# Selection by counting for the first row tile too, in a fused two-layer transformer kernel

**Profiler page.** The page is one execution under the profiler, slowest core; times in us unless marked ns, Lnnn a source line. Parts: engine busy times, 40 slices in busy tenths (PEclk is TensorE's granted clock), DMA queues, the critical chain, the costliest instruction groups (busy, mean ns, idle before and its releaser), DMA issues. The chain is left out here.

```text
span 4473.0 us, 71395 instructions
## 1 busy us (share of the span) xinstructions
PE 3736.4 (84%) x22928; PEld 3069.4 (69%) x22928; DVE 3304.4 (74%) x8998; ACT 2454.3 (55%) x5244; POOL 1532.7 (34%) x3759
## 2 busy tenths in 40 slices
PE   2378998998678898999867888899976799989997
PEld 1267777777556777777755777778764677777886
DVE  5977778884587788888378777888828777888851
ACT  0256567664256666676225666666623566676642
POOL 2254334431244443332114444433212543344210
PEclk8567778667767777776666777667766677786677
DMA  3000000000000000000000000000000000000000
GB/s 104 1 1 4 4 4 4 1 2 5 3 4 1 4 4 4 4 3 1 5 3 4 4 4 3 2 4 2 2 6 3 1 4 4 4 4 1 2 2 3
DMA packets 23915, 24.87 MB, mean 6 GB/s; under 512 B 6278, under 2 KB 22679, under 8 KB 23450
## 3 DMA queue, kind: packets, MB, share of 16 engines
q1 hardware_dynamic: 13198, 12.11, 0.9%
q10 hardware_dynamic: 10252, 7.38, 0.6%
HBM read 15.30 MB, written 4.19 MB: 4 GB/s over the span
## 5 line engine op out<-in xcount | busy, mean ns | idle before, releaser
L698 PEld LDWEIGHTS ps_o<-v,probs 128*128 128x128 f32 x4608 | 770.4, 254 | 205.7 <-ACT probs L897 135.0
L698 PE MATMUL ps_o<-v,probs 128*128 128x17 f32 x4608 | 800.4, 312 | 132.2 <-ACT probs L897 110.0
L889 ACT ACTIVATE signs<-scores,limit 128x256 bf16<-128x256 f32 (+6 forms) x896 | 743.4, 830 | 265.0 <-POOL limit L1038 109.9
L897 ACT ACTIVATE probs<-ring 128x512 f32<-128x512 f32 (+3 forms) x768 | 373.4, 486 | 746.5 <-PE ring L677 712.4
L1216 DVE MAX8 tops<-rest 128x8 f32<-128x256 f32 (+6 forms) x896 | 741.9, 828 | 30.9
L1038 POOL TENSOR_SCALAR limit<-sums,step_size,limit 128x1 f32<-128x1 f32 x448 | 201.5, 450 | 1250.1 <-ACT signs L889 1250.1
L676 PE MATMUL ring<-qT,kT 128*128 128x128 bf16 x2304 | 430.6, 266 | 117.1 <-issue 109.9
L677 PE MATMUL ring<-identb,drop 128*128 128x128 bf16 x2304 | 434.7, 268 | 0.0
L1165 DVE TENSOR_SCALAR_CACHE_REDUCE scores<-sring 128x512 f32<-128x512 f32 (+3 forms) x768 | 401.1, 545 | 41.3 <-PE sring L650 38.1
L676 PEld LDWEIGHTS ring<-qT,kT 128*128 128x128 bf16 x2304 | 285.4, 124 | 181.2 <-issue 163.1
L889 ACT ACTIVATE signs<-scores,first_limit 128x256 bf16<-128x256 f32 (+6 forms) x448 | 371.1, 828 | 64.8 <-DVE scores L1165 14.8
(11 more groups left out here) (193 smaller groups left out, 7180.6 us busy)
## 6 DMA issues: line engine op xcount, KB each, us to landing
w<-in_W ACTq DMA_DIRECT2D x2, 2048.0 KB, 11.1
X<-in_x SPq DMA_DIRECT2D x32, 128.0 KB, 2.1
out<-X SPq DMA_DIRECT2D x32, 128.0 KB, 1.7
down_rows<-in_W_con ACTq DMA_DIRECT2D x1, 1024.0 KB, 5.7
up_rows<-in_W_expT SPq DMA_DIRECT2D x1, 1024.0 KB, 11.4
w_qkv<-in_WqkvT SPq DMA_DIRECT2D x1, 768.0 KB
down_tree<-in_down_tree ACTq DMA_DIRECT2D x1, 512.0 KB
up_tree<-in_up_tree SPq DMA_DIRECT2D x1, 512.0 KB
```

The source lines that it names most:

```text
L698: last = nc.tensor.matmul(ps_o[:, h, :], probs[:, pv[0] % NP, j * P:(j + 1) * P], k["v0"][:, kt, h, :], start=(kt == 0), stop=(kt == t))
L889: nc.scalar.activation(signs[:, 0:width], scores[:, n % NS, 0:width], ACT.Sign, bias=at, scale=-1.0, accum_out=sums[:, n % NR, j:j + 1]).t ...
L897: nc.scalar.activation(probs[:, ex[0] % NP, 0:cw], ps[:, 0:cw], ACT.Exp, scale=1.0 / SCALE)\
```

**Timings so far.**

- time, median of 3 runs (lowest to highest): 4473.59 us (4465.28 to 4477.45)
- profiled execution, its own time: 4474.75 us
- its span, core 0: 4473.0 us
- mean granted TensorE clock, share of full speed: 0.712
- TensorE matmuls busy: 3736.4 us (84%)
- VectorE busy: 3304.4 us (74%)
- ScalarE busy: 2454.3 us (55%)
- GpSimd busy: 1532.7 us (34%)
- one count on ScalarE (L889), mean of all widths: 830 ns
- one correction of a limit on GpSimd (L1038), mean: 450 ns

**Reference program.**

```python
scores = (einsum(qh_re, kt_re) + einsum(qh_im, kt_im)) / math.sqrt(dh)
scores = where(tril, scores * exp(log_decay), -inf)
attn = softmax(scores)
kk = ceil(0.0487 * N)                       # 50 of 1024
thresh = top_k(attn, kk).values[..., -1:]
masked = attn * (attn >= thresh)
attn = masked / maximum(masked.sum(-1), 1e-9)
x = x + einsum(attn, v) @ Wo                # then LN, butterfly MLP, linear attention, experts
```

**Change tried.** The special case of tile 0 in the selection is removed: its heads count, correct and pick as those of the other tiles. For that the last stage of the query and key preparation (its spread stage, number 5, with the matmuls of stage 4 that feed it) also runs for tile 0. The table of the guess gets two more columns: for rows of up to 50 keys (TOPK) a fixed first limit far below all visible scores, with a step of zero, and for every row its own middle of the rank in place of one constant per tile. The tile of the picked values gets a seventeenth element, set once to half the mask, so that the threshold never falls below it.

```diff
 def qstages_at(n, own):
-    return [(q, t)] if own and q is not None and 0 <= t < T and (q, t) != (QSTAGES - 1, 0) else []
+    return [(q, t)] if own and q is not None and 0 <= t < T else []
 def limit_tables():
-    return np.stack([mid * SCALE, -SCALE / (2 * slope)], 1).astype(np.float32)
+    short = np.arange(N) < TOPK
+    above_row = np.where(short, np.arange(N) + 1, AIM)
+    middle = (np.arange(N) // P + 1) * P / 2 - above_row
+    return np.stack([np.where(short, 0, mid * SCALE), np.where(short, 0, -SCALE / (2 * slope)), np.where(short, MASK / 2, 0),
+                     -middle], 1).astype(np.float32)
...
-        pick = sb("pick", [P, WINDOW])
+        pick = sb("pick", [P, WINDOW + 1])
...
 # counts_in
-                    if head is not None and H <= head < HEADS]
+                    if head is not None and 0 <= head < HEADS]
 # TensorE: q_last, and the slot loop
-                        elif q == 4 and t > 0:
+                        elif q == 4:
...
-                        if own and H <= n + 1 < HEADS:
+                        if own and 0 <= n + 1 < HEADS:
                             count_far(n + 1)
 # ScalarE: count
-                            act.wait_ge(s["guess_ready"], n // H)
+                            act.wait_ge(s["guess_ready"], n // H + 1)
 # GpSimd: qstage 5, correct
-                            pool.wait_ge(s["form_ready"], t)
+                            pool.wait_ge(s["form_ready"], t + 1)
-    ...first_limit[:, half, :], spread[:, :], k["guess"][:, t, 0:1], 1.0, ALU.mult, ALU.mult))
+    ...first_limit[:, half, :], spread[:, :], k["guess"][:, t, 0:1], k["guess"][:, t, 2:3], ALU.mult, ALU.add))
-    ...rank[:, r:r + 1], at, 0.5, -aim(t) / 2, ALU.mult, ALU.add))
+    ...rank[:, r:r + 1], at, k["root"][:, 0:1], k["guess"][:, t, 3:4], ALU.mult, ALU.add))
 # VectorE: once, ahead of the slots
+                    if not older:
+                        nc.vector.memset(pick[:, WINDOW:WINDOW + 1], MASK / 2).then_inc(s["floor_set"], 1)
+                        dve.wait_ge(s["floor_set"], 1)
 # VectorE: select
-                        if t == 0:
-                            dve.wait_ge(s["copied"], copied_upto(n))
-                            largest(n, link, ROUNDS)
-                            link(nc.vector.tensor_scalar(thr[:, 0:1], tops[:, TOPK - 1:TOPK], MASK / 2, None, ALU.max))
-                        else:
-                            dve.wait_ge(s["limit_set"], counted_upto(n, COUNTS - 1))
-                            ...
+                        dve.wait_ge(s["limit_set"], counted_upto(n, COUNTS - 1))
+                        ...
-                            link(nc.vector.scalar_tensor_tensor(pick[:, :], k["place"][:, :], ...
+                        link(nc.vector.scalar_tensor_tensor(pick[:, 0:WINDOW], k["place"][:, :], ...
                         link(nc.vector.max(thr[:, :], pick[:, :]))
 # VectorE: the slot loop
-                        if own and H <= n < HEADS:
+                        if own and 0 <= n < HEADS:
                             fetch_far(n)
...
-            "guess": sb("guess", [P, T, 2]), "gram": sb("gram", [P, H, DH], BF16),
+            "guess": sb("guess", [P, T, 4]), "gram": sb("gram", [P, H, DH], BF16),
```

More of the change, by code:

```diff
@@ L1007, in qstage @@
                                 nc.gpsimd.tensor_scalar(step[:, i, :], spread[:, :], k["guess"][:, t, 1:2], part, ALU.mult, ALU.mult)
-                            link(nc.gpsimd.tensor_scalar(first_limit[:, half, :], spread[:, :], k["guess"][:, t, 0:1], 1.0, ALU.mult, ALU.mult))
+                            link(nc.gpsimd.tensor_scalar(first_limit[:, half, :], spread[:, :], k["guess"][:, t, 0:1], k["guess"][:, t, 2:3], ALU.mult, ALU.add))
                             link(nc.gpsimd.tensor_scalar(spread[:, :], spread[:, :], 0.0, -MASK, ALU.is_equal, ALU.mult))
@@ L1040, in correct @@
                         else:
-                            link(nc.gpsimd.tensor_scalar(rank[:, r:r + 1], at, 0.5, -aim(t) / 2, ALU.mult, ALU.add))
+                            link(nc.gpsimd.tensor_scalar(rank[:, r:r + 1], at, k["root"][:, 0:1], k["guess"][:, t, 3:4], ALU.mult, ALU.add))
                             nc.gpsimd.tensor_scalar(far[:, r:r + 1], rank[:, r:r + 1], rank[:, r:r + 1], FAR, ALU.mult, ALU.is_gt)\
@@ L1199, in select @@
                         sc, left = scores[:, n % NS, 0:width], rest[:, 0:width]
-                        if t == 0:
-                            dve.wait_ge(s["copied"], copied_upto(n))
-                            largest(n, link, ROUNDS)
-                            link(nc.vector.tensor_scalar(thr[:, 0:1], tops[:, TOPK - 1:TOPK], MASK / 2, None, ALU.max))
-                        else:
-                            dve.wait_ge(s["limit_set"], counted_upto(n, COUNTS - 1))
-                            steps[0] += 1
[L1209 to L1212, removed]
-                            dve.wait_ge(s["dve_step"], steps[0])
[L1214 to L1238, removed]
@@ new lines, in select @@
+                        dve.wait_ge(s["limit_set"], counted_upto(n, COUNTS - 1))
+                        steps[0] += 1
+                        nc.vector.scalar_tensor_tensor(left, sc, limit[:, r, 2:3], sc, ALU.is_gt, ALU.subtract, reverse1=True)\
+                          .then_inc(s["dve_step"], 1)
+                        dve.wait_ge(s["drained"], far_item[0])
+                        off_by = dve.value_load(far_rows[0:1, r:r + 1].bitcast(mybir.dt.int32))
+                        dve.wait_ge(s["dve_step"], steps[0])
@@ new lines, in select, with redo_link @@
+                        for i in range(0, WINDOW, 8):
+                            steps[0] += 1
+                            nc.vector.max(tops[:, i:i + 8], left).then_inc(s["dve_step"], 1)
+                            if i + 8 < WINDOW:
+                                dve.wait_ge(s["dve_step"], steps[0])
+                                link(nc.vector.match_replace(out=left, in_to_replace=tops[:, i:i + 8], in_values=left, imm_value=TAKEN))
+                        with dve.If(off_by > 0):
+                            dve.sem_clear(s["redo_step"])
+                            dve.wait_ge(s["dve_step"], steps[0])
+                            redo = [0]
+                            def redo_link(ins):
+                                redo[0] += 1
+                                ins.then_inc(s["redo_step"], 1)
+                                dve.wait_ge(s["redo_step"], redo[0])
+                            largest(n, redo_link, ROUNDS)
+                            redo_link(nc.vector.tensor_copy(tops[:, 0:WINDOW], tops[:, TOPK - 1:TOPK].broadcast_to([P, WINDOW])))
+                            redo_link(nc.vector.memset(rank[:, r:r + 1], -float(N)))
@@ L1239, in select @@
+                        dve.wait_ge(s["dve_step"], steps[0])
+                        link(nc.vector.scalar_tensor_tensor(pick[:, 0:WINDOW], k["place"][:, :], rank[:, r:r + 1], tops[:, 0:WINDOW],
+                                                            ALU.is_lt, ALU.subtract, reverse1=True))
+                        link(nc.vector.max(thr[:, :], pick[:, :]))
                         if n >= NM:
@@ L1387, in program @@
                  "neg_ready", "drop_ready", "exped", "pv_done", "o_ready", "low_ready", "low_exped", "feat_sum", "feat_ready",
-                 "x3_ready", "gated", "out_ready", "pool_step", "dve_step", "redo_step"]
+                 "x3_ready", "gated", "out_ready", "pool_step", "dve_step", "redo_step", "floor_set"]
         sems = {"x_loaded": [ctx.enter_context(nc.semaphore(f"x_loaded{t}")) for t in range(T)],
```

**Effect.** The edit hardly moved the run time (-0.24%).

The changed kernel takes 4459.17 us (median of 10 runs, 4455.43 to 4461.23) against 4469.44 us for the kernel before in 10 runs: a ratio of 0.9976, 95% interval 0.9967 to 0.9985. That is faster by about 10 us, or 0.24%.

A forecast was written before the change was run, and what follows sets the result against it. VectorE was taken to set the pace in tile 0, until TensorE's older work binds in later batches. Gains of about 29 us in batch 0 and 18 us in each other sum to 83 us: 4392, rounded to 4398 us, range 4350 to 4448.

The forecast's parts named there:

- three ScalarE counts and five GpSimd operations per head, which overlap: Tile 0's heads, work added: these operations run beside other work, with no cost of their own given per head.
- the 2.6 us of a head: Tile 0, 128 keys: estimated time of a head selecting by counting, against 5.0 us of VectorE time now.
- a head at 3.23 us: A head selecting by counting at 256 keys passes in 3.23 us copy to copy, everything included; basis for 128 keys.
- the work removed from VectorE: Tile 0, per head: two MAX8 and one replacement stay of seven and six; some 2.4 us go, 39 us per batch.
- lead-in: Chain ahead of a batch's first head: matmuls, VectorE and GpSimd operations, three counts; 10 us in batch 0, 5 us in others.
- only the first nine or ten heads of a later batch gain: Batches 1 to 3, tile 0: only these heads precede the TensorE-bound part; 23 - 5, about 18 us gained each.
- The fallback: Guesses for rows of 50 to 128 keys miss the window; seven rounds repeat, 4.27 us more per head, about 4590 us.
- every GpSimd operation there at about 0.45 us: Chain ahead of the first head: about nine GpSimd operations of some 0.45 us.

**Why the prediction was wrong.**

- **Main cause.** The shorter selection did give VectorE its time back, but the counts that it needs cost nearly all of it again. With only three rounds on VectorE for tile 0 and no counts at all, the kernel took 4364.4 us, 105 us less than the kernel before; with the counts it takes 4459.2 us. The largest part of these 95 us that a run singled out is waiting on ScalarE. In tile 0 it now counts each head three times, and ahead of the second and third counts it waits until GpSimd has corrected the limit: 89.1 us of idle time over 64 heads, in which the exponentials, copies and GELUs behind the count in ScalarE's order stand still. With the second and third counts taking the first limit instead, so that they don't wait, and all operations kept, the kernel fell from 4449.8 us to 4405.1 us (both without the test for counts that miss the window of 16, which costs some 9 us). That is 45 us, or 42 us when each is set against the kernel before as it ran beside it. With VectorE relieved of its wait for the limit but ScalarE's waits kept it stayed at 4438.0 us. So for this part what counts is that ScalarE stands still, not that the limit comes late for VectorE.
- **The step that failed: "three ScalarE counts and five GpSimd operations per head, which overlap".** They were given no cost beyond the 2.6 us of a head. Measured, they cost 95 us of the 105 us that the shorter selection earns. About 9 us of that is the test for a missed window, 42 to 45 us the wait for the corrections, and 41 to 45 us the rest. By the profiles of the kernel without these waits and of the one without counts, 21 us of the rest lie in tile 0's heads (54.8 against 51.6 us in batch 0, 86 to 88 against 80 to 81 us in the others) and 7 us ahead of the first head. So the counts' own 77.0 us on ScalarE, the corrections' time in GpSimd's order and VectorE's wait together are worth little more than 20 us there; how they share it was not separated. What is left of the rest these two profiles cannot place, as the profiled execution without counts took 4379.0 us, 15 us more than the median of its runs.
- **The step that gave a false price: a head at 3.23 us.** That was one undisturbed slot of tile 1. All of tile 1's 16 heads took 77.3 us in the same batch, 4.8 us each, as its other slots carry stages of the layers behind and the preparation of the next tile as well. A correction that falls into that preparation waits for it: one first count ended at 139.64 us, GpSimd was busy until 143.63 us with five operations of the preparation, and the next count began at 145.47 us. Tile 0 came to 67.4 / 16 = 4.2 us per head in batch 0, not the 2.6 us that were estimated, and to 99.3 / 16 = 6.2 us in batch 1.
- **What held: the work removed from VectorE.** 2.4 us per head was forecast, and 153.8 us / 64 = 2.40 us was measured. What it earns by itself held too: 39 us in batch 0 and 23 us in each later batch were forecast, before the lead-in; with the later rounds left out and no counts, tile 0's heads took 39.0 us less in batch 0 (90.6 to 51.6 us) and 19 to 20 us less in the others (100.4 to 81.4 us in batch 1).
- **The idea that only the first nine or ten heads of a later batch gain,** as TensorE's older work limits the others, is borne out without counts: in batch 1 the first nine heads took 42.2 us in place of 61.4 us, and the other seven 39.2 us in place of 39.0 us. With the counts the first nine gained only 10.0 us, and the other seven, where no change was forecast, took 47.9 us, 8.9 us more than before. So the counts cost as much in the part that was thought safe as in the part that was to gain. Without the waits for the corrections (and without the test for a missed window) the two parts took 45.0 and 42.5 us.
- **The lead-in** (the last stage of the query and key preparation, now for tile 0 too, and the first counts) was put at 10 us for batch 0 and 5 us for each other one, 25 us in all. In batch 0 that was near: its first mask came 8.5 us later than with the shorter selection alone (119.8 against 111.3 us), and 5.3 us later than before. In the others it did not show: from a batch's last mask to the next one's first 116.4 to 116.6 us passed, before 115.8 to 121.4 us. The preparation stage by itself, added to the kernel before, cost about 5 us in all. So some 15 of the 25 us were too much, which by luck hid part of the other error.
- **The fallback**, named as the way to a slower kernel, was not taken in the profiled run: no row of its seven rounds appears among VectorE's groups. Its price of 4590 us does not come out of the terms given: 4.27 - 2.4 us more for each of 64 heads and 25 us of lead-in would make about 4620 us.

The Trainium skill says in "PSUM — Partial Sum Buffer", section "Engine vs sequencer instructions", that the queues of ScalarE, VectorE and GpSimd are strictly first in, first out. This trace agrees: in the 5.67 us between 139.81 and 145.47 us ScalarE ran nothing else, and GpSimd took the waiting correction only after its five longer operations and two short ones that stood ahead of it.

**What to carry to other kernels.**

Before work is moved from a busy engine to idle ones, look at the order of those engines: a short operation that needs an answer from another engine, issued back to back with its question, idles its whole queue for the round trip, and for longer where the answering engine has long operations in its own order. Such a chain is better priced by a whole tile of the same kind, with everything that shares the queues, than by its best slot: here 4.8 us was nearer to the 4.2 us of batch 0 than 2.6 us was. It also has to be priced where another engine was thought to set the pace, as 8.9 us per batch were lost there. A test that splits such a cost well keeps every operation and removes one wait.

**What the runs showed that was not expected.**

GpSimd's power operation in the spread stage (the last stage of the query and key preparation) is no short one: 2.93 us for 16 columns (timeline of the kernel after, ahead of batch 0's first head), half of GpSimd's part of that stage, which ran from 107.40 to 113.20 us.

```profile
107.40 2.93 POOL L1008 TENSOR_TENSOR spread<-spread,root 128x16 f32<-128x16 f32 x1 [8.58 <-DVE spread L1163]
```

Its wait of 8.58 us is for VectorE's result from the quadratic form; the prediction had put every GpSimd operation there at about 0.45 us.
